# Moving the softmax reciprocal of an attention stage from ScalarE (Ln, Exp) to VectorE (one reciprocal)

## The chip, the cores and the metric

The kernel runs on one core of a Trainium2 chip. The metric is the device time of one launch in microseconds. Before the change the median of three runs is 1562.24 us (1561.48 to 1562.31). The profiled execution is the one of 1561.48 us; its profile spans 1559.7 us from the first to the last instruction, so 1.8 us of it lie outside the span.

## The reference

Two transformer layers on an input of 32 x 256 x 128. Only a piece of the first one matters here, the attention of layer 0, whose softmax runs over the queries (axis 1 of the array cut below is the batch axis):

```python
Q = (x @ Wq.T + bq).reshape(B, S, H, dk)          # B 32, S 256, H 16, dk 8
K = (x @ Wk.T + bk).reshape(B, S, H, dk)
V = (x @ Wv.T + bv).reshape(B, S, H, dk)
scores = jnp.einsum('bqhd,bkhd->hbqk', Q, K)
attn = jax.nn.softmax(scores, axis=1)             # over b, the 32 batches
heads = jnp.einsum('hbqk,bkhd->bqhd', attn, V).reshape(B, S, dm)
```

So for each head, query and key position, 32 values (one for each batch) are exponentiated after their maximum is subtracted, summed, and divided by the sum. The rest of the model (layer norms, a mixture of 8 experts with one choice, a banded attention, a mixture with two choices) is computed by other stages that the change doesn't touch.

## The kernel before

The program runs in stages that are each closed by a barrier of all engines: projections and routing, the attention of layer 0, experts of layer 0, the middle stage, experts of layer 1, the last sums. The change lies in the attention stage alone (L573 to L1021).

That stage handles 64 units, four for each of 16 heads: a unit is one half of the queries by one half of the keys (128 x 128) for all 32 batches. `h` is the head, `j` the quarter, `u = 4h + j` the unit. All loops are unrolled, and the order on each engine is as the code is written. For each unit:

- TensorE (`s1_group`, L718) computes the scores of 16 batches at a time into `pA`, twice. `pA` has one buffer: the next group waits until VectorE has reduced the last one (`b_red`).
- VectorE (`group_max`, L830, and `unit_max`, L837) takes the maximum over the 16 batches of each group, and then over the two groups, into `nm`.
- ScalarE (`high_part`, L911) and GpSimd (`low_part`, L981) split the negated maximum into two bf16 parts `mh` and `ml`.
- TensorE (`s2_group`, L730) computes the scores again, four batches at a time into two buffers `pB`, with the maximum subtracted by two matmuls against an identity. ScalarE exponentiates each group into `Ex` (L942), which holds four units.
- VectorE (`half_sum`, L844) sums `Ex` over the batches, in two halves, into `Z`. `Z` has two buffers.
- ScalarE (`inverse`, L926) forms R = exp(-ln Z) with two ACTIVATEs.
- GpSimd (L1010) multiplies `Ex` by R into `En`, which lies in the room of `V` and has two buffers; this is called the normalisation of a unit below. It then issues one indirect DMA that scatters rows for the experts.
- TensorE (`pv_group`, L747) multiplies the normalised weights with the values into `pO`, and ScalarE copies that out (`evac`, L917).

The engines work on different units at a time. TensorE's body of unit u issues the scores of unit u+2, the second scores of unit u and the value matmuls of unit u-3. VectorE's body of unit u is: first group maximum of u+2, first half sum of u-1, second group maximum of u+2, unit maximum of u+2, second half sum of u-1. ScalarE's body of u has eight exponentials, and after the second of them `inverse(u - 2)`.

Of the kernel before, what the change touches and what calls it, by code (L numbers as in the profile page):

```python
# [4 lines left out]
F32 = mybir.dt.float32  # L5
# [3 lines left out]
ALU = mybir.AluOpType  # L9
ACT = mybir.ActivationFunctionType  # L10
AX = mybir.AxisListType

P = 128
# [6 lines left out]
H = 16  # L20
# [42 lines left out]
def is_last(t, n):  # L63
    return isinstance(t, int) and t == n - 1
# [7 lines left out]
def started(t, k):  # L72

    return not isinstance(t, int) or t >= k


def chain(eng, sem, base):

    state = [0]

    def link(ins):
        state[0] += 1
        ins.then_inc(sem, 1)
        eng.wait_ge(sem, base + state[0])
    return link
# [21 lines left out]
def layer_kernel(nc, x, Wq, bq, Wk, bk, Wv, bv, Wo, bo, gate0_w, gate0_b, w1_0, b1_0, w2_0, b2_0,  # L107
# [23 lines left out]
    with ctx:  # L131
        def sb(name, shape, dt=F32, c=ctx):
            return c.enter_context(nc.sbuf_tensor(name, shape, dt))
# [4 lines left out]
        def sem(name):  # L138
            return ctx.enter_context(nc.semaphore(name))
# [433 lines left out]
        with ExitStack() as ph:  # L573
# [8 lines left out]
            Ex = sb("Ex", [P, 4, P, B], F32, ph)  # L582
# [3 lines left out]
            En = V[:].rearrange("p h n d -> p (h n d)").rearrange("p (s b q) -> p s b q", s=2, b=B)  # L586
            mh = sb("mh", [P, 4, P], BF16, ph)
            ml = sb("ml", [P, 4, P], BF16, ph)
            Z = sb("Z", [P, 2, P], F32, ph)
            R = sb("R", [P, 2, P], F32, ph)  # L590
            Oev = sb("Oev", [P, 2, NBG, P], F32, ph)

# [26 lines left out]
            b_s2 = sem("b_s2")  # L619
            b_exp = sem("b_exp")  # L620
            b_sum = sem("b_sum")
            b_ln = sem("b_ln")
            b_r = sem("b_r")
            b_norm = sem("b_norm")
            b_vh = [sem("b_vh0"), sem("b_vh1")]
# [4 lines left out]
            b_idx = sem("b_idx")  # L630
            b_sc = [sem("b_sc0"), sem("b_sc1")]
            LOADS = 2 * NPART * 16
            INV_AT = 1

            room = Ex[:, 0, :, :].rearrange("p q b -> p (q b)")[:, 0:3 * NB0 * E + E * NS * TOPK]
            pad_fill, pad_tags, pad_rows, pad_copies, pads_written, table_parts = blocks("r0", 0, rows0, T, xs0_d, eb0, bs0, NB0, room, ph)
# [191 lines left out]
            @block.vector  # L828
            def _(dve):
                def group_max(u, g):  # L830
                    dve.wait_ge(b_s1, NM * u + g + 1)
                    if g == 0 and u >= 1:
                        dve.wait_ge(b_nm, u)
                    dve.tensor_reduce(mg[:, :, g], pA[:].rearrange("p b q -> p q b"),  # L834
                                      AX.X, ALU.max).then_inc(b_red, 1)

                def unit_max(u, j):  # L837

                    dve.wait_ge(b_red, NM * u + NM)
                    if u >= 4:  # L840
                        dve.wait_ge(b_m, u - 3)
                    dve.tensor_reduce(nm[:, j, :], mg[:], AX.X, ALU.max, negate=True).then_inc(b_nm, 1)

                def half_sum(v, j, i):  # L844

                    dve.wait_ge(b_exp, NBG * v + NBG)
                    if i == 0 and v >= 2:
                        dve.wait_ge(b_r, v - 1)
                    q = slice(i * P // 2, (i + 1) * P // 2)
                    dve.tensor_reduce(Z[:, j % 2, q], Ex[:, j, q, :], AX.X, ALU.add).then_inc(b_sum, 1)  # L850

                def body(h, s):
                    for j in range(4):
                        u = 4 * h + j
                        more = j < 2 or not is_last(h, H)
                        v, vj = u - 1, (j + 3) % 4
                        summed = j > 0 or started(h, 1)

                        if more:
                            group_max(u + 2, 0)  # L860
                        if summed:
                            half_sum(v, vj, 0)
                        if more:
                            group_max(u + 2, 1)
                            unit_max(u + 2, (j + 2) % 4)
                        if summed:
                            half_sum(v, vj, 1)

                def choose_rows():

                    link = chain(dve, b_rt, 0)
                    link(dve.tensor_reduce(rowm[:], lg0[:], AX.X, ALU.max))
                    link(dve.tensor_tensor(oh, lg0[:], rowm[:].unsqueeze(2).broadcast_to([P, NS, E]), ALU.is_equal))
                    link(dve.tensor_tensor(oh, oh, prio[:].unsqueeze(1).broadcast_to([P, NS, E]), ALU.mult))
                    link(dve.tensor_reduce(rowm[:], oh, AX.X, ALU.max))
                    dve.tensor_tensor(oh, oh, rowm[:].unsqueeze(2).broadcast_to([P, NS, E]), ALU.is_equal)\
                       .then_inc(b_hit, 1)
                    dve.wait_ge(b_cnt, 1)
                    link(dve.tensor_copy(total[:], pB[0:NS, 0, 0, 0:E]))
                    dve.tensor_tensor(before, below[0:NS, 0:NS].unsqueeze(2).broadcast_to([NS, NS, E]),  # L880
                                      total[:].unsqueeze(1).broadcast_to([NS, NS, E]), ALU.mult).then_inc(b_before, 1)
                    dve.wait_ge(b_cnt, 2)
                    dve.tensor_tensor(rows0[:], pB[:, 0, 1, 0:E], region[:], ALU.add)
                    link(dve.tensor_tensor(rk, pB[:, 1, :, :].rearrange("p b q -> p (b q)")
                                           .rearrange("p (n e) -> p n e", e=E),
                                           region[:].unsqueeze(1).broadcast_to([P, NS, E]), ALU.add))
                    link(dve.tensor_tensor(rk, oh, rk, ALU.mult))
                    link(dve.tensor_reduce(rowf[:], rk, AX.X, ALU.add))
                    dve.tensor_copy(row0[:], rowf[:]).then_inc(b_row, 1)

                dve.memset(pO[:], 0.0).then_inc(b_z, 1)
                choose_rows()
                parts = table_parts(dve)
                parts[0]()
                for u in range(2):
                    for g in range(NM):
                        group_max(u, g)
                    unit_max(u, u)
                sweep(H, body)
                last = 4 * H - 1  # L900
                half_sum(last, 3, 0)
                half_sum(last, 3, 1)
                dve.wait_ge(b_norm, 4 * H - 3)
                for part in parts[1:]:
                    part()
                dve.wait_ge(c_s, 16 * SMALL)
                dve.tensor_tensor(b2x[:], b2x[:], bo_bc[:].unsqueeze(1).broadcast_to([P, E, D]), ALU.add)

            @block.scalar
            def _(act):  # L910
# [12 lines left out]
                    g = slice(half * NBG // 2, (half + 1) * NBG // 2)  # L923
                    act.copy(Oev[:, qh, g, :], pO[:, g, :]).then_inc(b_oev, 1)

                def inverse(v, j):  # L926

                    act.wait_ge(b_sum, 2 * v + 2)
                    act.activation(Z[:, j % 2, :], Z[:, j % 2, :], ACT.Ln).then_inc(b_ln, 1)
                    if v >= 2:  # L930
                        act.wait_ge(b_norm, v - 1)
                    act.wait_ge(b_ln, v + 1)
                    act.activation(R[:, j % 2, :], Z[:, j % 2, :], ACT.Exp, scale=-1.0).then_inc(b_r, 1)  # L933

                def body(h, s):
                    for j in range(4):
                        u = 4 * h + j
                        if started(h, 1):
                            act.wait_ge(b_norm, u - 3)
                        for g in range(NBG):  # L940
                            act.wait_ge(b_s2, NBG * u + g + 1)
                            act.activation(Ex[:, j, :, BG * g:BG * (g + 1)],  # L942
                                           pB[:, g % 2, :, :].rearrange("p b q -> p q b"),
                                           ACT.Exp).then_inc(b_exp, 1)
                            if g == INV_AT and u >= 2:
                                inverse(u - 2, (j + 2) % 4)
                            if g == 5 and j % 2 == 0 and started(h, 1):
                                evac(h - 1, j // 2, 0)
                            if g == 6 and (j < 2 or not is_last(h, H)):
                                high_part(u + 2, (j + 2) % 4)  # L950
                        if j == 1:
                            if started(h, 2):
                                act.wait_ge(b_sc[s], 32 * (h - s))
                            act.copy(idx[:, s, :], row0[:, bass.ds(h * SUB, SUB)]).then_inc(b_idx, 1)
                        if j % 2 == 0 and started(h, 1):
                            evac(h - 1, j // 2, 1)
# [9 lines left out]
                act.wait_ge(b_qk[0][0], LOADS)  # L966
                store_v(act, VPART * len(V_AT))
                act.wait_ge(b_row, 1)
                nc.scalar.preload_act_table_set("natural_log_exp_and_others")
                high_part(0, 0)  # L970
                high_part(1, 1)
                sweep(H, body)
                inverse(4 * H - 2, 2)
                inverse(4 * H - 1, 3)
                for qh in range(2):
                    evac(H - 1, qh, 0)
                    evac(H - 1, qh, 1)
# [283 lines left out]
        with ExitStack() as ph:  # L1261
# [29 lines left out]
            v = first_w[:, 8 * TT:9 * TT].rearrange("p (j d) -> p j d", d=D)  # L1291
# [642 lines left out]
```

## Time and profile before

| what | value |
|---|---|
| median of the runs | 1562.24 us |
| the profiled execution's own time | 1561.48 us |
| span of its profile | 1559.7 us |
| busy share of the span: TensorE, VectorE, ScalarE, GpSimd | 89%, 69%, 48%, 67% |
| attention stage: first group maximum to the next stage's first matmul | 112.4 to 768.5 us |
| mean granted TensorE clock | 0.952 |

Busy shares are means over stages with different limits. In the slices of the page the attention stage is the part from the fourth to about the nineteenth slice: TensorE and VectorE both show a 9 there, GpSimd a 9, ScalarE a 6. The profile's chain of waits reaches only through the last stage, 2% of the span, so it says nothing on attention; for that the timelines, the groups of instructions with the idle time before them and the busy time by stretch have to be read.

### The profile page before, as it was taken

Reading aid. Unit: us, or ns where it says so; the run is one execution under the profiler, and the core shown is the slowest. Engines: PE = TensorE matmul, PEld = TensorE weight load, DVE = VectorE, ACT = ScalarE, POOL = GpSimd, SP = SyncE. Lnnn points to the kernel's source line nnn. Section 1 sums busy time; section 2 is a strip of 40 time slices with the busy share of each in tenths; the row PEclk is TensorE's granted clock in tenths of the full one; section 3 lists DMA queues with packets and bytes.
Section 4 is the critical chain, followed back from the end, with each engine's and each line's share of the span. In section 5 each row is a group of like instructions: output and inputs, shape, how many; then the busy total and the mean of one; then the engine's idle time right before and its main releaser. Section 6 shows DMA issues by size and latency. Waiting matters only on the chain. (4 is left out here: it accounts for less than half of the span.)

```text
span 1559.7 us, 41742 instructions
## 1 busy us (share of the span) xinstructions
PE 1388.5 (89%) x14844; PEld 1080.5 (69%) x14845; DVE 1068.8 (69%) x1847; ACT 754.0 (48%) x1694; POOL 1046.1 (67%) x763
## 2 busy tenths in 40 slices
PE   7858999999999999999499977998999699999960
PEld 5635666666666666665399975876677599999960
DVE  5648999999999999997765544765844433333329
ACT  7814666666666666666144433543343344444430
POOL 6725999999999999999444434467877444444430
PEclk9969999999999999999699997999999899999995
DMA  7975333333333333322245522011111122222228
GB/s 225 301 212 147 78 91 90 91 89 92 90 89 90 89 90 89 90 59 100 76 142 169 158 87 82 28 42 49 47 45 46 39 70 66 66 66 66 68 77 289
DMA packets 112207, 155.18 MB, mean 99 GB/s; under 512 B 17856, under 2 KB 85696, under 8 KB 107200
## 3 DMA queue, kind: packets, MB, share of 16 engines
q1 hardware_dynamic: 78496, 106.64, 25.3%
q0 software_dynamic: 13344, 27.92, 5.4%
q10 hardware_dynamic: 20224, 18.65, 3.8%
q8 instruction: 97, 1.59, 0.4%
q14 instruction: 46, 0.38, 0.1%
HBM read 95.33 MB, written 57.82 MB: 98 GB/s over the span
## 5 line engine op out<-in xcount | busy, mean ns | idle before, releaser
L1010 POOL TENSOR_TENSOR V<-Ex,R 128x4096 f32<-128x4096 f32 x64 | 478.0, 7468 | 39.2 <-ACT R L933 39.1
L942 ACT ACTIVATE Ex<-pB 128x512 f32<-128x512 f32 x512 | 305.8, 597 | 231.1 <-PE pB L741 214.7
L834 DVE TENSOR_REDUCE mg<-pA 128x128 f32<-128x2048 f32 x128 | 292.8, 2287 | 28.7 <-PE pA L724 28.7
L850 DVE TENSOR_REDUCE Z<-Ex 128x64 f32<-128x2048 f32 x128 | 291.0, 2276 | 7.1 <-ACT Ex L942 7.1
L1095 POOL DMA_INDIRECT y_d<-x1yb,x1xb x136 | 131.6, 968 | 151.2 <-DVE x1yb L1232 144.7
L736 PE MATMUL pB<-mh,identb 128*128 128x512 bf16 x512 | 196.4, 384 | 0.2
L736 PE MATMUL pB<-ml,identb 128*128 128x512 bf16 x512 | 193.4, 378 | 0.0
L751 PE MATMUL pO<-V,Vh 128*8 128x128 f32 x4096 | 161.2, 278 | 15.4 <-POOL V L1010 15.3
L1772 POOL DMA_INDIRECT xs_d<-d_xn,d_idx x128 | 131.0, 1023 | 42.1 <-issue 35.3
L1232 DVE COPY x1yb<-x1pY 128x128 f32<-128x128 f32 x136 | 39.7, 292 | 160.9 <-PE x1pY L1129 160.9
L1118 PE MATMUL x1pU<-x1xT,x1w1s 128*128 128x128 f32 x1088 | 145.1, 276 | 0.2 <-ACT x1xT L1156 0.2
L1129 PE MATMUL x1pY<-w,x1hT 128*128 x1088 | 143.7, 275 | 0.0
L1095 POOL DMA_INDIRECT y_d<-x0yb,x0xb x72 | 68.9, 958 | 99.6 <-DVE x0yb L1229 99.3
L1118 PEld LDWEIGHTS x1pU<-x1xT,x1w1s 128*128 128x128 f32 x1088 | 132.2, 192 | 1.3 <-ACT x1xT L1156 0.5
L1129 PEld LDWEIGHTS x1pY<-w,x1hT 128*128 128x128 f32 x1088 | 132.5, 192 | 0.1
L1168 ACT ACTIVATE x1hT<-x1pU 128x512 f32<-128x512 f32 x136 | 81.2, 597 | 88.6 <-PE x1pU L1118 87.8
L741 PEld LDWEIGHTS pB<-qk 72*128 72x128 bf16 x1024 | 78.5, 96 | 61.1
L741 PEld LDWEIGHTS pB<-w 72*128 72x128 bf16 x1024 | 78.5, 97 | 61.2
L751 PEld LDWEIGHTS pO<-V,Vh 128*8 128x8 f32 x4096 | 88.2, 90 | 43.4 <-POOL V L1010 16.8
L741 PE MATMUL pB<-qk 72*128 72x128 bf16 x1024 | 99.2, 218 | 0.0
L741 PE MATMUL pB<-w 72*128 72x128 bf16 x1024 | 99.2, 218 | 0.0
L1118 PE MATMUL x0pU<-x0xT,x0w1s 128*128 128x128 f32 x576 | 78.4, 280 | 1.6 <-ACT x0xT L1156 0.9
(267 smaller groups left out, 2505.1 us busy)
## 6 DMA issues: line engine op xcount, KB each, us to landing
w<-qs_d SPq DMA_DIRECT2D x48, 192.0 KB
w<-ks_d SPq DMA_DIRECT2D x48, 192.0 KB
qk<-qs_d SPq DMA_DIRECT2D x48, 192.0 KB
qk<-ks_d SPq DMA_DIRECT2D x48, 192.0 KB
x1xb<-xs_d SPq DMA_DIRECT2D x136, 64.5 KB
f_ye<-y_d SPq DMA_DIRECT2D x16, 512.0 KB, 4.8
qs_d<-parts SPq DMA_DIRECT2D x16, 384.0 KB, 2.7
ks_d<-parts SPq DMA_DIRECT2D x16, 384.0 KB, 2.9
```

The lines of the kernel that those rows point to most:

```text
L736: nc.tensor.matmul(pB[:, g % 2, :, :], identb[:], m[:, j, :].unsqueeze(1).broadcast_to([P, BG, P]), start=(i == 0), stop=False, skip_group ...
L741: ins = nc.tensor.matmul(pB[:, g % 2, c, :], qk[s][:, 1, kc * HT + tok:kc * HT + tok + P], qk[s][:, 0, qh * HT + tok:qh * HT + tok + P], s ...
L751: ins = nc.tensor.matmul(pO[32 * c:32 * c + DK, g, :], Vh[:, s, kc * B + BG * g + c, :], En[:, j % 2, BG * g + c, :], start=(kc == 0 and g ...
L834: dve.tensor_reduce(mg[:, :, g], pA[:].rearrange("p b q -> p q b"), AX.X, ALU.max).then_inc(b_red, 1)
L850: dve.tensor_reduce(Z[:, j % 2, q], Ex[:, j, q, :], AX.X, ALU.add).then_inc(b_sum, 1)
L942: act.activation(Ex[:, j, :, BG * g:BG * (g + 1)], pB[:, g % 2, :, :].rearrange("p b q -> p q b"), ACT.Exp).then_inc(b_exp, 1)
L1010: pool.tensor_tensor(En[:, j % 2, :, :].rearrange("p b q -> p q b"), Ex[:, j, :, :], R[:, j % 2, :].unsqueeze(2).broadcast_to([P, P, B]), ...
L1095: pool.indirect_dma_start(out=y, out_offset=bass.IndirectOffsetOnAxis(xb[:, q, D:DR].bitcast(U32), 0), in_=yb[:, q, :], in_offset=None).th ...
L1118: ins = nc.tensor.matmul(pU[q % 2][:, c // 2, c % 2 * P:(c % 2 + 1) * P], w1s[:, q % 4, c * P:(c + 1) * P], xT[:, q % 2, :], start=True, s ...
L1129: ins = nc.tensor.matmul(pY[q % 2][:].unsqueeze(1), hT[:, q % 2, c, :], w2L[:, bass.ds(e, 1), c, :], start=(c == 0), stop=(c == HC - 1))
L1168: ins = act.activation(hT[:, q % 2, :, :].rearrange("p (a c) t -> p a (c t)", a=2), pU[q % 2][:, :, 0:2 * P], ACT.Silu)
L1772: pool.indirect_dma_start(out=xs1_d, out_offset=bass.IndirectOffsetOnAxis(idx[:, i, n:n + 1], 0), in_=xn[:, n, :], in_offset=None).then_in ...
```

## The change

ScalarE loses `inverse`, both its ACTIVATEs and the hand-written load of an activation table that holds both functions. VectorE gets an `inverse` of one RECIPROCAL, placed right after the second half sum of the same unit. It waits for VectorE's own two half sums (`b_sum`) and for the normalisation of two units before (`b_norm`), which frees R's buffer. `Z` shrinks to one buffer; its reuse waits for the reciprocal before (`b_r`), an instruction of the same engine. GpSimd's and TensorE's instructions stay as they are.

```diff
-            Z = sb("Z", [P, 2, P], F32, ph)
+            Z = sb("Z", [P, P], F32, ph)
...
                 def half_sum(v, j, i):
 
                     dve.wait_ge(b_exp, NBG * v + NBG)
-                    if i == 0 and v >= 2:
-                        dve.wait_ge(b_r, v - 1)
+                    if i == 0 and (not isinstance(v, int) or v >= 1):
+                        dve.wait_ge(b_r, v)
                     q = slice(i * P // 2, (i + 1) * P // 2)
-                    dve.tensor_reduce(Z[:, j % 2, q], Ex[:, j, q, :], AX.X, ALU.add).then_inc(b_sum, 1)
+                    dve.tensor_reduce(Z[:, q], Ex[:, j, q, :], AX.X, ALU.add).then_inc(b_sum, 1)
+
+                def inverse(v, j):
+                    dve.wait_ge(b_sum, 2 * v + 2)
+                    if not isinstance(v, int) or v >= 2:
+                        dve.wait_ge(b_norm, v - 1)
+                    dve.reciprocal(R[:, j % 2, :], Z[:]).then_inc(b_r, 1)
...
                         if summed:
                             half_sum(v, vj, 1)
+                            inverse(v, vj)
...
                 half_sum(last, 3, 0)
                 half_sum(last, 3, 1)
+                inverse(last, 3)
...
-                def inverse(v, j):
-
-                    act.wait_ge(b_sum, 2 * v + 2)
-                    act.activation(Z[:, j % 2, :], Z[:, j % 2, :], ACT.Ln).then_inc(b_ln, 1)
-                    if v >= 2:
-                        act.wait_ge(b_norm, v - 1)
-                    act.wait_ge(b_ln, v + 1)
-                    act.activation(R[:, j % 2, :], Z[:, j % 2, :], ACT.Exp, scale=-1.0).then_inc(b_r, 1)
...
-                            if g == INV_AT and u >= 2:
-                                inverse(u - 2, (j + 2) % 4)
...
-                nc.scalar.preload_act_table_set("natural_log_exp_and_others")
...
-                inverse(4 * H - 2, 2)
-                inverse(4 * H - 1, 3)
```

VectorE, in the middle of the attention stage, one body and the start of the next. `mg` takes a group maximum, `nm` the unit maximum, `Z` a half sum. Before:

```order
L834 TENSOR_REDUCE mg<-pA 128x128 [waits b_nm,b_s1]
L850 TENSOR_REDUCE Z<-Ex 128x64 [waits b_r,b_exp]
L834 TENSOR_REDUCE mg<-pA 128x128 [waits b_s1]
L842 TENSOR_REDUCE nm<-mg 128x128 [waits b_m,b_red]
L850 TENSOR_REDUCE Z<-Ex 128x64 [waits b_exp]
L834 TENSOR_REDUCE mg<-pA 128x128 [waits b_nm,b_s1]
```

VectorE at the same place of the changed kernel (its line numbers are two lower up to the half sum):

```order
L832 TENSOR_REDUCE mg<-pA 128x128 [waits b_nm,b_s1]
L848 TENSOR_REDUCE Z<-Ex 128x64 [waits b_r,b_exp]
L832 TENSOR_REDUCE mg<-pA 128x128 [waits b_s1]
L840 TENSOR_REDUCE nm<-mg 128x128 [waits b_m,b_red]
L848 TENSOR_REDUCE Z<-Ex 128x64 [waits b_exp]
L854 RECIPROCAL R<-Z 128x128 [waits b_norm,b_sum]
L832 TENSOR_REDUCE mg<-pA 128x128 [waits b_nm,b_s1]
```

Between the second half sum and the first group maximum of the next body stands one more instruction, with a wait on the half sum just ahead of it.

ScalarE in the same stretch, one body before (`Ex` is written by the exponentials, `mh` is the high part of the maximum):

```order
L942 ACTIVATE Ex<-pB 128x128x4 [waits b_s2,b_norm]
L942 ACTIVATE Ex<-pB 128x128x4 [waits b_s2]
L929 ACTIVATE Z<-Z 128x128 [waits b_sum]
L933 ACTIVATE R<-Z 128x128 [waits b_ln,b_norm]
L942 ACTIVATE Ex<-pB 128x128x4 [waits b_s2] x5
L915 CAST mh<-nm 128x128 [waits b_s2,b_nm]
L942 ACTIVATE Ex<-pB 128x128x4 [waits b_s2]
L942 ACTIVATE Ex<-pB 128x128x4 [waits b_s2,b_norm]
```

ScalarE in the changed kernel:

```order
L939 ACTIVATE Ex<-pB 128x128x4 [waits b_s2,b_norm]
L939 ACTIVATE Ex<-pB 128x128x4 [waits b_s2] x6
L921 CAST mh<-nm 128x128 [waits b_s2,b_nm]
L939 ACTIVATE Ex<-pB 128x128x4 [waits b_s2]
L939 ACTIVATE Ex<-pB 128x128x4 [waits b_s2,b_norm]
```

The two ACTIVATEs behind the second exponential are gone, and nothing takes their place.

## Rows read from the trace of the kernel before

**Rows 1.** Busy time by stretch: start-up of attention, its steady part, its end.

```profile
138.10:172.85 34.75, 32.73 (x435) 21.73 (x434) 34.61 (x20) 21.33 (x45) 31.88 (x16) 1.00 0.40 106
185.05:718.18 533.13, 533.13 (x7921) 357.13 (x7920) 511.30 (x275) 325.08 (x674) 491.08 (x166) 1.00 0.35 86
718.18:768.47 50.29, 28.71 (x473) 18.00 (x472) 42.13 (x36) 17.43 (x36) 40.81 (x11) 0.84 0.29 99
```

**Rows 2.** Groups of instructions, 185 to 718 us: busy, mean ns | idle before, releaser.

```profile
L1010 POOL TENSOR_TENSOR V<-Ex,R 128x4096 f32<-128x4096 f32 x56 | 419.1, 7483 | 37.8 <-ACT R L933 37.8
...
L834 DVE TENSOR_REDUCE mg<-pA 128x128 f32<-128x2048 f32 x110 | 251.6, 2287 | 20.0 <-PE pA L724 20.0
...
L724 PE MATMUL pA<-qk 72*128 72x128 bf16 x896 | 59.8, 220 | 0.0
...
L983 POOL TENSOR_TENSOR ml<-nm,mh 128x128 bf16<-128x128 f32 x55 | 24.1, 438 | 1.6
```

**Rows 3.** Timeline of VectorE, steady part: start us, us, instruction, idle before.

```profile
301.37 2.29 DVE L834 TENSOR_REDUCE mg<-pA 128x128 f32<-128x2048 f32 x1 [0.36 <-PE pA L724]
...
308.42 2.27 DVE L850 TENSOR_REDUCE Z<-Ex 128x64 f32<-128x2048 f32 x1
311.06 2.29 DVE L834 TENSOR_REDUCE mg<-pA 128x128 f32<-128x2048 f32 x1 [0.36 <-PE pA L724]
```

**Rows 4.** Timeline of ScalarE and GpSimd at the same place.

```profile
308.42 0.31 ACT L933 ACTIVATE R<-Z 128x128 f32<-128x128 f32 x1
...
308.87 7.46 POOL L1010 TENSOR_TENSOR V<-Ex,R 128x4096 f32<-128x4096 f32 x1 [0.69 <-ACT R L933]
```

**Rows 5.** Timeline of VectorE, start-up, before the value matmuls have begun.

```profile
138.10 2.28 DVE L834 TENSOR_REDUCE mg<-pA 128x128 f32<-128x2048 f32 x1
140.42 0.42 DVE L842 TENSOR_REDUCE nm<-mg 128x128 f32<-128x256 f32 x1
140.75 2.28 DVE L850 TENSOR_REDUCE Z<-Ex 128x64 f32<-128x2048 f32 x1
142.95 2.28 DVE L834 TENSOR_REDUCE mg<-pA 128x128 f32<-128x2048 f32 x1
...
147.34 2.28 DVE L834 TENSOR_REDUCE mg<-pA 128x128 f32<-128x2048 f32 x1
...
165.81 2.28 DVE L834 TENSOR_REDUCE mg<-pA 128x128 f32<-128x2048 f32 x1
```

**Rows 6.** The only reciprocal before (last stage), and two tensor-tensor forms beside it.

```profile
1517.57 0.55 DVE L1867 RECIPROCAL f_gate<-f_gate 128x64 f32<-128x64 f32 x1
1518.16 0.23 DVE L1868 TENSOR_TENSOR f_gate<-f_low,f_gate 128x64 f32<-128x64 f32 x1
...
L1655 DVE TENSOR_TENSOR b2x<-b2x 128x128 f32<-128x128 f32 x4 | 1.2, 292 | 0.1
```

**Rows 7.** Timeline of GpSimd at the start-up: two normalisations in a row.

```profile
144.91 7.37 POOL L1010 TENSOR_TENSOR V<-Ex,R 128x4096 f32<-128x4096 f32 x1
...
153.79 7.48 POOL L1010 TENSOR_TENSOR V<-Ex,R 128x4096 f32<-128x4096 f32 x1
```

**Rows 8.** Timeline at the end: VectorE's last group maximum, and the last normalisations.

```profile
718.18 2.29 DVE L834 TENSOR_REDUCE mg<-pA 128x128 f32<-128x2048 f32 x1 [0.36 <-PE pA L724]
...
724.94 7.40 POOL L1010 TENSOR_TENSOR V<-Ex,R 128x4096 f32<-128x4096 f32 x1
...
751.28 7.15 POOL L1010 TENSOR_TENSOR V<-Ex,R 128x4096 f32<-128x4096 f32 x1
```

**Rows 9.** VectorE's last work in the stage, and the next stage's first matmul.

```profile
743.46 5.66 DVE L529 TENSOR_TENSOR r0cnt<-rows,region 128x8 f32<-128x8 f32 x1
...
751.66 6.79 DVE L533 COPY r0end<-r0nblk 128x8 f32<-128x8 f32 x1
...
766.94 1.22 DVE L907 TENSOR_TENSOR b2x<-b2x,bo_bc 128x1024 f32<-128x1024 f32 x1
...
768.47 4.42 PE L192 MATMUL x0pU<-identb 128*128 128x512 bf16 x10 [6.38 <-PEq L573]
```

More of the change, by code:

```diff
@@ L621, in layer_kernel @@
             b_sum = sem("b_sum")
-            b_ln = sem("b_ln")
             b_r = sem("b_r")
@@ L632, in layer_kernel @@
             LOADS = 2 * NPART * 16
-            INV_AT = 1
             room = Ex[:, 0, :, :].rearrange("p q b -> p (q b)")[:, 0:3 * NB0 * E + E * NS * TOPK]
```

## The prediction

> **What bounds the kernel now.** The chain of waits ends in the last stage and doesn't reach attention, so I began with busy time by stretch. In the steady part of attention TensorE is busy for all of its 533.13 us, VectorE for 511.30, GpSimd for 491.08 and ScalarE for 325.08 [rows 1]. The groups confirm it: TensorE's score matmuls show no idle time before them, while VectorE idles 20.0 us ahead of the group maximum and GpSimd 37.8 us ahead of the normalisation [rows 2]. The stretch holds 110 group maxima, two for each unit, so 55 units: 533.13 / 55 = 9.693 us for each. TensorE sets that pace.
>
> How close is VectorE behind? Its idle time is 20.0 / 55 = 0.36 us a unit [rows 2], in one place: the second group maximum, which waits for scores [rows 3]. Durations can't simply be added, since VectorE starts the next independent instruction some 0.09 us before the modelled end of the last one. The start-up gives the true floor, because there the value matmuls haven't begun and VectorE waits for nobody: its second group maxima start at 138.10, 147.34, and 165.81 [rows 5], three units in 27.71 us, or 9.237 us a unit. So VectorE's slack in the steady part is 9.693 - 9.237 = 0.456 us a unit. GpSimd's own floor is 153.79 - 144.91 = 8.88 us [rows 7], and ScalarE is far from any bound.
>
> **The change part by part.**
>
> ScalarE loses two ACTIVATEs a unit, the second 0.31 us long [rows 4]. It was busy 325 of 533 us [rows 1], and TensorE, the only one that could be paid by a faster ScalarE, waits for nobody. Worth nothing. The table load that goes stood before the first unit, in front of work that waits for VectorE's first maxima: nothing.
>
> GpSimd gets R earlier. Now it starts 0.69 us late because R comes late [rows 4]; that is not on the path in the steady part, as TensorE doesn't wait for it. It matters at the end only, below.
>
> VectorE gets 64 reciprocals of 128 x 128. The trace has one reciprocal, of 128 x 64, 0.55 us [rows 6]. The tensor-tensor operations beside it took 0.23 us for 64 elements and 0.29 us for 128, so one of them is 0.16 us fixed and 1 ns an element [rows 6]. If the reciprocal has the same fixed part, 0.55 - 0.16 = 0.39 us is for 64 elements, 6.1 ns each, and 128 take 0.16 + 0.79 = 0.95 us. I take that. The low end: all that it takes beyond a tensor-tensor is fixed, 0.29 + (0.55 - 0.23) = 0.61 us. The high end: it simply doubles, 1.10 us.
>
> The Trainium skill (VectorE: DVE Perf Modes, Walkthrough: the 8-slice pipeline in each mode) says that the reciprocal is an iterative divide with a repeat count of 8. Read as 8 cycles of 0.96 GHz an element, an estimate, 64 elements would take 533 ns and the fixed 0.16 us, 0.69 us in all; the trace's 0.55 us speaks against it. By that rule 128 would take 1.07 + 0.16 = 1.23 us, and the time below would be some 17 us longer.
>
> What a reciprocal adds to VectorE's pace: it depends on the half sum ahead of it, so that must finish first. A dependent instruction behind a reduction starts 2.32 us after it (138.10 to 140.42), an independent one 2.20 us (140.75 to 142.95) [rows 5]: 0.12 us more. The group maximum behind it is independent and starts about 0.09 us before its end, as in 140.42 + 0.42 against 140.75 [rows 5]. Together 0.12 + 0.95 - 0.09 = 0.98 us. VectorE's floor becomes 9.237 + 0.98 = 10.22 us, above TensorE's 9.693: the bound changes engine, and 0.456 of the 0.98 us is hidden by the idle time.
>
> Does anything else stop VectorE? The wait on `b_norm` asks for the normalisation of two units before. Count from the start T of a second group maximum. The second half sum starts at T + 2.65 (138.10 to 140.75) [rows 5], the reciprocal at T + 4.97 and ends at T + 5.92. GpSimd's multiply starts 0.14 us after R is there (308.42 + 0.31 to 308.87) [rows 4], at T + 6.07. With its own 8.88 us it is ready again at T + 14.95, when the next reciprocal, 10.22 us on, ends at T + 16.14. So GpSimd waits for R, the normalisation asked for is long done, and the wait costs nothing. `b_r`, for the single Z, is VectorE's own earlier instruction: nothing. TensorE, at 9.693 us of work in 10.22, will wait some 0.53 us a unit for the group maximum that frees `pA`. Its scores are still done ahead of need, as VectorE has a half sum of 2.2 us between two group maxima and the 16 matmuls take less.
>
> The sum. The last group maximum stands at 718.18 [rows 8], 60 units behind the one at 138.10. After the change it stands at 138.10 + 60 x 10.22 = 751.3 us, 33.1 us later. (The same by parts: 57 units at 0.53, and the first three, which had no idle time, at 0.98.) From there GpSimd sets the end: the normalisation of unit 60 starts 724.94 - 718.18 = 6.76 us behind it now [rows 8], and 6.07 after: 0.7 us back. The three behind it follow one another at GpSimd's own pace, until the last starts at 751.28 [rows 8]. VectorE's closing instructions follow the normalisations, since its copy of 8 elements took 6.79 us and ended when the last multiply did (751.28 + 7.15 = 758.43, 751.66 + 6.79 = 758.45) [rows 8, 9]; its last one ends at 768.16, and the next stage begins at 768.47 [rows 9]. That chain moves as a whole. The last reciprocal stands in front of it and has room, for the tensor-tensor behind it stalled 5.66 us anyway [rows 9]. In all 33.1 - 0.7 = 32.4 us. The profiled execution's 1561.48 becomes 1593.9 us; the median of the runs is 0.76 above it: 1594.6 us.
>
> At the low end of the reciprocal (0.61 us) the floor is 9.88 us, and the sum 60 x 9.88 - 580.1 - 0.7 = +12 us: 1574 us. At the high end (1.10) it is 10.37 us, +41 us: 1604 us.
>
> **The rivals.**
>
> First, the reciprocal fits into VectorE's slack, the side of "not slower". It decides below 0.456 - 0.03 = 0.42 us: TensorE then keeps its 9.693 us, the first units lose at most 1.8 us and the end gains 0.7, so 1561 to 1563 us. Against it stands that half the elements already took 0.55 us [rows 6]. For it: a single sample, from another stage.
>
> Second, VectorE and GpSimd get in each other's way. Two tiny VectorE instructions took 5.66 and 6.79 us while GpSimd multiplied, and the second ended with the multiply [rows 8, 9]. If the reciprocal is shut out in the same way, what counts is whether it falls into GpSimd's work. By the sum above GpSimd ends its multiply, DMA and low part at T + 14.95 - 10.22 = T + 4.73, and the reciprocal starts at T + 4.97. The margin is 0.24 us, and held up once, the pair falls into step, since the multiply waits for the reciprocal. If it is missed each time and the reciprocal waits for a whole low part (438 ns [rows 2]), 60 x 0.44 = 26 us come on top: 1621 us. If it waited for a whole multiply, GpSimd's cycle would be 8.88 and the reciprocal, 9.9 us, still under VectorE's.
>
> The Trainium skill (SBUF — State Buffer, Who interferes with whom) gives a rule for it: a VectorE instruction with one SBUF input outside the two-port modes does not contend with GpSimd. By it this rival is void; the copy of 8 elements is of the kind that the page counts as two-port, so the trace agrees, and doesn't show a reciprocal.
>
> Third, TensorE's clock falls because it now idles. In the start-up it was busy 32.73 of 34.75 us, 94%, and granted 1.00, that is 2.4 GHz; the forecast is 95%. At the end, busy 57%, it was 0.84 [rows 1]. At half clock its unit would double, some 580 us more. The start-up row speaks plainly against it.
>
> Fourth, the reciprocal's size is off to either end: 1574 to 1588, or 1600 to 1604 us.
>
> **How the numbers follow.** Forecast (0.9 to 1.0 us a reciprocal, VectorE the bound): 0.74. Size off: 0.09 each way. Blocked by GpSimd: 0.04. Clock: 0.01. Fits into the slack: 0.03. All but the last are slower, by more than 0.2% (3.1 us, about what a measurement of this kernel can tell from no change). So slower 0.96, same 0.03, faster 0.01. The range goes from the low end of the reciprocal to its high end: 1575 to 1605 us.
>
> **What would show it.** Right: 64 rows of a reciprocal of 128 x 128 at about 0.95 us; VectorE's second group maxima 10.22 us apart with no idle time before them; idle time on TensorE ahead of the scores, released by the group maximum, some 0.5 us a unit; GpSimd waiting for VectorE's R about 1.2 us a unit; the next stage starting near 801 us; everything behind shifted and of the same length. Wrong: second group maxima still 9.69 us apart (it fits), a reciprocal whose time varies with GpSimd's work (they block each other), a granted clock below 1.00 in the stretch (clock), or VectorE waiting on `b_norm`.

## The result

The changed kernel takes 1592.8 us (median of 4 runs, 1589.63 to 1595.75) against 1562.28 us (4 runs, 1561.48 to 1566.22). The ratio is 1.0184, with a 95% interval of 1.0166 to 1.0202: slower by 26 to 32 us. The forecast was 1594.6 us, in a range of 1575 to 1605. (The softmax runs over the 32 batches, as `axis=1` of the scores says, and not over the queries: the kernel's maxima and sums reduce the batch axis.) Times of later comparisons are against the kernel before on the same chip; from here "period" is the distance between two second group maxima of VectorE, one unit apart.

VectorE's timeline in the steady part of the changed kernel answers to [rows 3, 5] (start us, us, instruction, idle before):

```profile
305.01 2.28 DVE L832 TENSOR_REDUCE mg<-pA 128x128 f32<-128x2048 f32 x1
307.33 0.42 DVE L840 TENSOR_REDUCE nm<-mg 128x128 f32<-128x256 f32 x1
307.66 2.27 DVE L848 TENSOR_REDUCE Z<-Ex 128x64 f32<-128x2048 f32 x1
309.97 0.95 DVE L854 RECIPROCAL R<-Z 128x128 f32<-128x128 f32 x1
310.84 2.23 DVE L832 TENSOR_REDUCE mg<-pA 128x128 f32<-128x2048 f32 x1
312.99 2.27 DVE L848 TENSOR_REDUCE Z<-Ex 128x64 f32<-128x2048 f32 x1
315.17 2.28 DVE L832 TENSOR_REDUCE mg<-pA 128x128 f32<-128x2048 f32 x1
```

No row has idle time any more, and the period is 315.17 - 305.01 = 10.16 us, where it was 9.69 [rows 3]. The groups of the steady part, 185 to 745 us (busy, mean ns | idle before, releaser), answer to [rows 2]:

```profile
L1002 POOL TENSOR_TENSOR V<-Ex,R 128x4096 f32<-128x4096 f32 x56 | 416.5, 7437 | 67.5 <-DVE R L854 67.5
...
L832 DVE TENSOR_REDUCE mg<-pA 128x128 f32<-128x2048 f32 x111 | 250.2, 2254 | 0.0
...
L722 PE MATMUL pA<-w 72*128 72x128 bf16 x896 | 59.7, 220 | 11.2 <-DVE mg L832 11.2
L722 PE MATMUL pA<-qk 72*128 72x128 bf16 x868 | 58.0, 220 | 10.8 <-DVE mg L832 10.8
...
L854 DVE RECIPROCAL R<-Z 128x128 f32<-128x128 f32 x55 | 52.4, 953 | 1.9
```

The wait has changed sides. VectorE idled 20.0 us for TensorE's scores; now TensorE idles 11.2 + 10.8 = 22.0 us for VectorE's group maximum. GpSimd waits 67.5 us for R instead of 37.8, 1.2 us a unit instead of 0.7. The 1.9 us in front of the 55 reciprocals are the short gap behind the half sum that each depends on (307.66 + 2.27 = 309.93, and the reciprocal starts at 309.97). Over the whole stretch of 60 units, busy time by engine, then granted clock (TensorE first, VectorE third), answers to [rows 1]:

```profile
142.41:752.16 609.75, 582.97 (x8547) 387.70 (x8546) 605.61 (x361) 327.75 (x614) 533.47 (x185) 1.00 0.32 82
```

VectorE is busy 605.61 of 609.75 us, and TensorE's clock is still granted in full (1.00, 2.4 GHz) with 582.97 us busy. The 60 units take 609.75 us against 580.08 (718.18 - 138.10) [rows 5, 8]: 29.67 us more. Here is the end of the stage, VectorE's last group maximum, GpSimd's last normalisations and the next stage's first matmul, which answer to [rows 8, 9]:

```profile
752.16 2.28 DVE L832 TENSOR_REDUCE mg<-pA 128x128 f32<-128x2048 f32 x1
...
758.22 7.38 POOL L1002 TENSOR_TENSOR V<-Ex,R 128x4096 f32<-128x4096 f32 x1 [1.22 <-DVE R L854]
...
784.53 7.16 POOL L1002 TENSOR_TENSOR V<-Ex,R 128x4096 f32<-128x4096 f32 x1
...
801.73 3.80 PE L192 MATMUL x0pU<-identb 128*128 128x512 bf16 x10 [6.73 <-PEq L573]
```

From the last group maximum to the next stage are 49.57 us, against 50.29: 0.72 us back. So attention costs 29.67 - 0.72 = 28.95 us, inside the interval of the runs.

The rest doesn't belong to the change, though one pair of profiles could make one think so. The first profile of the changed kernel reaches its point 142.41 us after a start that took 138.10 before, and its later stages take 787.2 us instead of 791.2. The first two experiments settle that.

### The profile page after: what moved, and what is told of

The parts are those of the page before. It is cut to its first block and busy times, and to the rows that moved or that the text cites. A ratio compares the mean times of both kernels' runs of the same rounds, so it can differ in the third digit from the quotient of the medians.

```text
span 1588.9 us, 41679 instructions
## 1 busy us (share of the span) xinstructions
PE 1391.6 (88%) x14844; PEld 1079.3 (68%) x14845; DVE 1119.5 (70%) x1911; ACT 725.7 (46%) x1565; POOL 1043.7 (66%) x763
## 5 line engine op out<-in xcount | busy, mean ns | idle before, releaser
L832 DVE TENSOR_REDUCE mg<-pA 128x128 f32<-128x2048 f32 x128 | 288.8, 2256 | 8.4 <-PE pA L722 8.4
L722 PE MATMUL pA<-w 72*128 72x128 bf16 x1024 | 68.2, 220 | 16.6 <-DVE mg L832 16.6
```

## Experiments

**1 and 2. Both kernels profiled again**, unchanged.

> The kernel before, word for word, profiled once more. In the first pair of profiles the changed kernel reached the second group maximum of VectorE's body 1 at 142.41 us against 138.10, all of it before attention, and its stages behind attention were 4.1 us shorter (787.2 against 791.2), in code that the change leaves alone. Theory: both are scatter from one execution to the next. Then this profile also differs from the first by some microseconds in those two stretches, and by nothing (under 0.1 us) between the group maxima 60 units apart (580.08 us). Rival: they belong to the change; then this profile repeats 138.1 and 791.2 within 1 us.

> The changed kernel, word for word, profiled once more. Scatter theory: the two outer stretches again differ by some microseconds from the first profile of it (142.4 and 787.2), the 60 units between the group maxima take 609.75 us again. Rival (belongs to the change): 142.4 and 787.2 within 1 us.

| profile | up to the group maximum of body 1 | 60 units | to the next stage | the rest |
|---|---|---|---|---|
| before, first | 138.10 | 580.08 | 50.29 | 791.23 |
| before, again | 141.22 | 580.08 | 50.32 | 786.78 |
| changed, first | 142.41 | 609.75 | 49.57 | 787.17 |
| changed, again | 138.81 | 609.78 | 49.69 | 789.12 |

All in us. The outer stretches move by 2.0 to 4.5 us from one execution of the same kernel to the next; what lies between is the same to 0.03 us, and the end to 0.12 us. It is scatter. So each experiment below is read by its 60 units first, where 0.05 us a unit can be seen, and by the runs second.

**3. A second reciprocal.**

```diff
+                    dve.reciprocal(R2[:], Z[:])
                     dve.reciprocal(R[:, j % 2, :], Z[:]).then_inc(b_r, 1)
```

> A second reciprocal of 128 x 128 of the same Z into a spare tile stands in front of the real one. Theory (VectorE paces attention, each instruction of it counts in full): the second starts 0.87 us behind the first, the period goes from 10.163 to 11.03 us, 60 units bring 52 us, the time is 1645 us, ratio 1.053 to before. Rival (the pace comes from the hand-over to GpSimd or the single Z, not from VectorE's work; GpSimd waits 1.2 us a unit for R): under half of it, 1593 to 1615 us.

Measured: 1641.53 us, ratio 1.0486 (1.0468 to 1.0503). VectorE's timeline at the start-up:

```profile
140.44 2.28 DVE L833 TENSOR_REDUCE mg<-pA 128x128 f32<-128x2048 f32 x1
...
145.40 0.95 DVE L855 RECIPROCAL R<-Z 128x128 f32<-128x128 f32 x1
146.27 0.90 DVE L856 RECIPROCAL R<-Z 128x128 f32<-128x128 f32 x1
147.08 2.23 DVE L833 TENSOR_REDUCE mg<-pA 128x128 f32<-128x2048 f32 x1
151.42 2.28 DVE L833 TENSOR_REDUCE mg<-pA 128x128 f32<-128x2048 f32 x1
```

The period is 10.975 us (658.50 us for 60), 0.812 more than with one. VectorE's work passes through in full, so the rival is out. But a reciprocal costs 0.81 us where I had taken 0.87: the instruction behind a reciprocal, be it a second one (0.90 against 0.95) or a group maximum (2.23 against 2.28), takes some 0.05 us less.

**4. A reciprocal of 32 columns.**

```diff
-                    dve.reciprocal(R[:, j % 2, :], Z[:]).then_inc(b_r, 1)
+                    dve.reciprocal(R[:, j % 2, 0:32], Z[:, 0:32]).then_inc(b_r, 1)
```

> The reciprocal takes only 32 of the 128 columns of Z; the rest of R keeps ones that were written once, so a part of the normalisation is left out of the computation. Everything else, waits included, is as in the changed kernel. Theory: 0.16 + 32 x 0.0061 = 0.36 us, below the 0.42 us that VectorE has free, so TensorE paces again at 9.693 us a unit and the time is 1561 to 1563 us, ratio 1.000. Rival (the place and the waits of the reciprocal cost, whatever its length): a period of 9.9 us or more and 1575 us or more.

Measured: 1561.17 us, ratio 0.9985 (0.9972 to 0.9997); 60 units in 580.40 us, 9.693 us each in the steady part. VectorE's timeline, start-up and steady part:

```profile
138.93 2.28 DVE L832 TENSOR_REDUCE mg<-pA 128x128 f32<-128x2048 f32 x1
...
148.49 2.28 DVE L832 TENSOR_REDUCE mg<-pA 128x128 f32<-128x2048 f32 x1
...
302.51 2.29 DVE L832 TENSOR_REDUCE mg<-pA 128x128 f32<-128x2048 f32 x1
...
312.21 2.29 DVE L832 TENSOR_REDUCE mg<-pA 128x128 f32<-128x2048 f32 x1
```

The same place and the same waits cost nothing in the steady part once the instruction is short; over the 60 units they cost 0.3 us, all in the start-up. The end is 1.2 us shorter (49.06 us), since R comes earlier there. In the first nine periods, where VectorE paces, the period is 9.563 us: a reciprocal of 32 columns adds 9.563 - 9.237 = 0.326 us, one of 128 adds 10.163 - 9.237 = 0.926. From these two lengths follow 6.25 ns a column and 0.126 us besides.

**5. No inverse at all.**

```diff
-                            inverse(v, vj)
...
-                        pool.wait_ge(b_r, u + 1)
+                        pool.wait_ge(b_sum, 2 * u + 2)
```

VectorE's first half sum waits for the half sums of the unit before (`b_sum`) instead of `b_r`.

> No inverse anywhere: R keeps ones that were written once, GpSimd waits for the half sums (b_sum) in place of b_r, so the division by the sum is left out of the computation. This is the change's relief alone: ScalarE without its two ACTIVATEs, an early start for GpSimd, and nothing new on VectorE. Theory (TensorE paces at 9.693 us and waits for nobody): 580.1 us between the group maxima 60 units apart, the stage's end up to 1.7 us nearer, ratio 0.998 to 1.000, that is 1560 to 1563 us. Rival (a freer ScalarE lets TensorE run faster, so the change had a gain that the reciprocal ate): a period below 9.6 us and less than 1557 us.

Measured: 1561.10 us, ratio 0.9991 (0.9981 to 1.0001); 60 units in 580.09 us, the end 48.98 us. All that the change takes off ScalarE and gives to GpSimd is worth 1.3 us, and all of that lies at the end (with the reciprocal, which delays R, it was 0.7). TensorE didn't run a hundredth of a microsecond faster a unit. There was no gain for the reciprocal to eat.

**6. The reciprocal one instruction later.**

```diff
                             group_max(u + 2, 0)
+                        if u >= 2:
+                            inverse(u - 2, (j + 2) % 4)
                         if summed:
                             half_sum(v, vj, 0)
...
-                            inverse(v, vj)
```

> The reciprocal stands one instruction later, behind the next body's first group maximum, so that it no longer waits for the half sum just ahead of it. Theory (of the 0.926 us that it adds a unit, 0.12 is the wait for the half sum): the period falls from 10.163 to 10.05 us, 60 units give back 6.9 us, and the end loses up to 2.1 us because R comes later: 4 to 7 us less than the changed kernel, ratio 1.014 to 1.016 to before. Rival (the later R makes the normalisation late for TensorE's value matmuls, by 0.4 us a unit, and that becomes the pace): period 10.16 us or more, ratio 1.018 or more.

Measured: 1600.22 us, ratio 1.0240 (1.0225 to 1.0255), slower than the changed kernel: the theory as I had put it missed, and period and ratio came out as the rival had them. Its cause was another, though. VectorE's timeline shows where the time went:

```profile
301.05 2.28 DVE L832 TENSOR_REDUCE mg<-pA 128x128 f32<-128x2048 f32 x1
303.25 0.94 DVE L854 RECIPROCAL R<-Z 128x128 f32<-128x128 f32 x1
304.30 2.29 DVE L848 TENSOR_REDUCE Z<-Ex 128x64 f32<-128x2048 f32 x1
306.50 2.28 DVE L832 TENSOR_REDUCE mg<-pA 128x128 f32<-128x2048 f32 x1
...
316.79 2.28 DVE L832 TENSOR_REDUCE mg<-pA 128x128 f32<-128x2048 f32 x1
```

The wait for the half sum ahead is gone, but the half sum behind now overwrites the single Z that the reciprocal reads. It starts 1.05 us behind the reciprocal instead of 0.87, and the 0.05 us of grace is lost too (2.29). The period is 10.29 us. The late R did make TensorE wait for GpSimd, 0.5 us a unit:

```profile
PE pO L749 <- POOL V L1004: 23.2, 45, 0.8
```

In the steady part VectorE still shows no idle time, so that wait took the place of TensorE's wait for the group maximum and isn't the pace, as run 9 confirms. Only the start-up has idle time on VectorE: 1.19 us in front of a group maximum that waits for TensorE's scores, and later 0.47 us in front of a half sum.

**7. Two buffers of Z, the reciprocal where the change puts it.** `Z` is `[P, 2, P]` again, with the wait for `b_r` of two units before.

> The changed kernel with two buffers of Z and the old wait of the first half sum (b_r of two units before). Theory: the wait on the single Z is for VectorE's own earlier instruction and costs nothing, period 10.163 us, ratio 1.018. Rival: it costs part of the time; then the period falls by 0.05 us or more, and the time by 3 us or more.

Measured: 1591.17 us, ratio 1.0187 (1.0172 to 1.0202); 60 units in 609.77 us. The single Z costs nothing in that place.

**8. The last two normalisations on VectorE**, in the kernel before.

```diff
+                for v in (4 * H - 2, 4 * H - 1):
...
+                    dve.tensor_tensor(En[:, v % 2, :, :].rearrange("p b q -> p q b"), Ex[:, v % 4, :, :],
+                                      R[:, v % 2, :].unsqueeze(2).broadcast_to([P, P, B]),
+                                      ALU.mult).then_inc(b_norm, 1)
...
+                        if u < 4 * H - 2:
```

> The kernel before, with the last two of the 64 normalisations done by VectorE, which is idle there, in place of GpSimd. It aims below both kernels. Theory: at the stage's end GpSimd's chain of multiplies (7.2 us each) and then VectorE's tables of 9.7 us are the path; on VectorE a multiply of 128 x 4096 takes 4.4 us (4096 at 1 ns and the fixed 0.16), both end at about 752.3 us in the first profile's time instead of 758.4, the tables, none of which is then hidden, take 12.4 us behind it, and the next stage begins 3.4 us earlier: ratio 0.998. Rival: VectorE and GpSimd wait for each other more than that, or the stores of the attention's output end the stage: ratio 1.000.

Measured: ratio 1.0017 (1.0005 to 1.0028), slightly slower. 60 units take 580.07 us as ever, the end 52.41 instead of 50.3. VectorE's and GpSimd's timeline:

```profile
745.25 14.40 DVE L907 TENSOR_TENSOR V<-Ex,R 128x4096 f32<-128x4096 f32 x2
759.50 0.16 DVE L529 TENSOR_TENSOR r0cnt<-rows,region 128x8 f32<-128x8 f32 x1
```

```profile
745.28 7.76 POOL L1024 DMA_INDIRECT xs_d<-xr,idx  x1 [0.30 <-issue]
```

The two multiplies took 7.06 and 7.20 us on VectorE, not the 4.4 us of my estimate of 1 ns an element. GpSimd isn't why: the second ran while GpSimd did nothing from 753.04 on. Their write goes across the tile; whether that is why was not tried. And with GpSimd's multiplies gone, the tensor-tensor of 8 columns behind took 0.16 us, where it took 5.66 beside one [rows 9].

While the first multiply ran, GpSimd's DMA issue took 7.76 us instead of 1.01. The kernel before has the same on a small scale:

```profile
749.15 1.22 DVE L530 TENSOR_TENSOR Ex<-r0cnt,thr 128x1024 f32<-128x1024 f32 x1
```

```profile
749.25 2.01 POOL L1017 DMA_INDIRECT xs_d<-xr,idx  x1
```

All thirteen profiles have this pair but that of run 8, where GpSimd has no issue left beside that instruction. Of the DMA issues that follow the normalisations, 14 in all profiles together took longer than 1.01 us. Each of the 14 ran beside a tensor-tensor of VectorE and ended 0.7 to 0.9 us behind it; issues beside reductions alone took no more than 1.01.

**9. The reciprocal one later, with two buffers of Z.** Runs 6 and 7 together.

> The reciprocal one instruction later, as in the run before, and two buffers of Z, so that the half sum behind it need not wait for it either. With one Z the wait had only moved: the half sum started 1.05 us behind the reciprocal in place of 0.87, and the period was 10.292 us. Theory (VectorE's own waits, at the half sum ahead and at the one behind, make the difference): the reciprocal costs 0.81 us, the period is 10.05 us, 60 units give back 6.9 us against the changed kernel, a stall of about 1.6 us at the start-up and 0.9 us at the end stay: ratio 1.015 to 1.017 to before. Rival (GpSimd's late multiply, for which TensorE now waits 0.5 us a unit, is the pace): period 10.2 us or more, ratio 1.020 or more.

Measured: 1586.37 us, ratio 1.0150 (1.0119 to 1.0180). VectorE's timeline:

```profile
300.23 2.28 DVE L832 TENSOR_REDUCE mg<-pA 128x128 f32<-128x2048 f32 x1
302.54 0.42 DVE L840 TENSOR_REDUCE nm<-mg 128x128 f32<-128x256 f32 x1
302.88 2.28 DVE L848 TENSOR_REDUCE Z<-Ex 128x64 f32<-128x2048 f32 x1
305.07 2.28 DVE L832 TENSOR_REDUCE mg<-pA 128x128 f32<-128x2048 f32 x1
307.26 0.94 DVE L854 RECIPROCAL R<-Z 128x128 f32<-128x128 f32 x1
308.12 2.23 DVE L848 TENSOR_REDUCE Z<-Ex 128x64 f32<-128x2048 f32 x1
310.27 2.28 DVE L832 TENSOR_REDUCE mg<-pA 128x128 f32<-128x2048 f32 x1
```

Behind each half sum and each first group maximum the next instruction, which doesn't depend on it, now starts 2.15 to 2.20 us later, and the period is 10.042 us (602.51 us for 60). Neither neighbour of the reciprocal waits. That gives 0.12 us a unit back, 7.2 us in 60, of which 1.0 go at the end (50.60 against 49.57). The start-up's stall didn't come back. It is the best of the places tried for this reciprocal, and still 0.35 us a unit above TensorE. One dependent pair is left: the unit maximum starts 2.31 us behind the second group maximum (300.23 to 302.54). Putting the reciprocal between those two was not tried.

**10. A reciprocal of 64 columns**, edited as in 4.

> The reciprocal of 64 of the 128 columns, the rest of R left at ones written once, so a part of the normalisation is left out. By the two lengths so far the reciprocal adds 0.126 us and 6.25 ns a column to VectorE's 9.237 us. Theory (the pace is the larger of VectorE's and TensorE's 9.693 us, and nothing else): 9.237 + 0.126 + 0.400 = 9.763 us a unit, 585.8 us for 60, and waits of TensorE for the group maximum of 0.07 us a unit. Rival (the change of pacemaker costs something by itself when both are near): more than 9.80 us a unit.

Measured in one profile: 9.763 us a unit, 585.78 us for 60. VectorE's timeline:

```profile
302.72 0.55 DVE L854 RECIPROCAL R<-Z 128x64 f32<-128x64 f32 x1
...
307.52 2.28 DVE L832 TENSOR_REDUCE mg<-pA 128x128 f32<-128x2048 f32 x1
...
317.28 2.28 DVE L832 TENSOR_REDUCE mg<-pA 128x128 f32<-128x2048 f32 x1
```

VectorE's floor (its pace where it waits for nobody), 9.237 + 0.126 + 0.400, is the pace to the third decimal, 0.07 us above TensorE's. The periods for 32, 64 and 128 columns follow max(9.693, 9.237 + 0.126 + 0.00625 n). Its two constants were taken from 32 and 128 columns, so 64 is the one that tests it. TensorE's waits for the group maximum, expected at 0.07 us a unit, show only in front of its weight loads, which overlap the matmuls.

**11. VectorE's last addition moved up**, in the kernel before, ahead of the last two half sums.

> The kernel before; only the last operation of VectorE in the stage, an addition of 128 x 1024 (1.22 us) that nothing in the stage needs, stands ahead of the last two half sums, where VectorE is idle. Theory (VectorE's closing operations end the stage): the distance from the last group maximum to the next stage's first matmul falls from 50.3 to 49.1 us, the time by 1.2 us, less than the runs can tell (ratio 0.999). The addition waits there for GpSimd's multiply to end, and that has room. Rival (the stores of the attention's output end the stage): 50.3 us as before.

Measured: ratio 0.9999 (0.9987 to 1.0011). The end took 51.13 us, not 49.1. The addition waited for GpSimd's multiply, as expected, and that wasn't free:

```profile
737.05 7.28 DVE L902 TENSOR_TENSOR b2x<-b2x,bo_bc 128x1024 f32<-128x1024 f32 x1
...
754.56 7.16 POOL L1010 TENSOR_TENSOR V<-Ex,R 128x4096 f32<-128x4096 f32 x1
```

The last normalisation starts 33.9 us behind the last group maximum (754.56 - 720.66) instead of 33.1. GpSimd's DMA issue beside the addition is why: it took 1.79 us instead of 1.01 (743.43 to 745.22, 0.9 us behind the addition's end), as in run 8, and the two multiplies behind it start that much later. And VectorE's last operation now ends at 770.2, 1.6 us ahead of the next stage (771.79), where it was 0.3 before. The last stores of the attention's output were issued until 767.46, 4.3 us ahead; in the kernel before it was 764.39 and 4.1 us. So two ends lie within about a microsecond of each other there, and the other one shows when the first is taken away. That the stores are the second was inferred from these distances and not tested alone.

No version that computes the whole softmax beats the kernel before. Run 4, which leaves out three quarters of the reciprocal, lies 0.03 to 0.28% below it.

## Why the prediction was right, and where it was off

- *TensorE sets the pace at 9.693 us, VectorE has 0.456 us free.* Right. Runs 4 and 5 keep 9.693 us with a short reciprocal and with none, and run 10 shows the pace leave TensorE as soon as VectorE's sum passes it.
- *ScalarE's relief is worth nothing.* Right: run 5.
- *The reciprocal takes 0.95 us* (0.61 to 1.10 as bounds). Right: 64 rows between 952 and 954 ns. The step from one row of 64 columns was the largest unknown of the sum. The split into 0.16 us fixed and 6.1 ns a column held: 353, 553 and 953 ns for 32, 64 and 128 columns are 0.153 us and 6.25 ns a column.
- *It adds 0.98 us to VectorE's pace.* This term of the sum was mis-sized: it added 0.926 us, and the period is 10.163, not 10.22. Its three parts were right: the reciprocal starts 2.31 us behind the half sum, 0.12 more than an independent instruction, takes 0.95, and the group maximum follows 0.87 us behind its start. Missing was the 0.05 us that the instruction behind a reciprocal saves, which run 3 shows twice over. In 60 units it makes 3.4 us: 29.7 measured, 33.1 forecast (0.2 of it from rounding 10.217 to 10.22).
- *TensorE waits some 0.53 us a unit for the group maximum.* The wait and its releaser are right, its size is less: 22.0 us in 55 units are 0.40 us, and the two periods differ by 10.163 - 9.693 = 0.47.
- *GpSimd waits for R, and `b_norm` and the single Z cost nothing.* Right: GpSimd's 1.2 us a unit came as forecast, and run 7 excludes the Z. The Z does cost in another place, though (run 6).
- *0.7 us come back at the end.* Right: 0.72, and 0.63 in the second pair. The normalisation of unit 60 starts 758.22 - 752.16 = 6.06 us behind the last group maximum, 6.07 forecast.
- *VectorE's closing chain ends the stage.* Only half right. It ends 0.3 us ahead of the next stage in both kernels, but run 11 shows that another end stands right behind it. For the change it made no difference, since both follow GpSimd's last multiply.
- *The next stage starts near 801 us.* It did, at 801.73, but by luck in part: this execution was 4.3 us late before attention had reached its steady part, and the second profile has 798.28.
- *1594.6 us.* 1.8 us above the measured 1592.8, and nearer than the sum deserves: it forecast 32.4 us for attention, where 28.95 and 29.07 were measured. The medians of the runs differ by 30.5; the other 1.5 us lie within what the stages outside attention scatter.
- *VectorE and GpSimd block each other* (rival). Out, by rows of the changed kernel's end, where reciprocals fall into GpSimd's multiplies:

```profile
758.22 7.38 POOL L1002 TENSOR_TENSOR V<-Ex,R 128x4096 f32<-128x4096 f32 x1 [1.22 <-DVE R L854]
...
766.71 7.35 POOL L1002 TENSOR_TENSOR V<-Ex,R 128x4096 f32<-128x4096 f32 x1
...
775.19 7.23 POOL L1002 TENSOR_TENSOR V<-Ex,R 128x4096 f32<-128x4096 f32 x1
```

```profile
762.69 0.95 DVE L854 RECIPROCAL R<-Z 128x128 f32<-128x128 f32 x1
...
768.26 0.95 DVE L854 RECIPROCAL R<-Z 128x128 f32<-128x128 f32 x1
...
776.83 0.95 DVE L854 RECIPROCAL R<-Z 128x128 f32<-128x128 f32 x1
777.70 4.67 DVE L529 TENSOR_TENSOR r0cnt<-rows,region 128x8 f32<-128x8 f32 x1
```

All three reciprocals run inside a multiply and take 0.95 us. The tensor-tensor of 8 columns right behind the last takes 4.67 us and ends at 782.37, when the multiply does (782.42). The Trainium skill (SBUF — State Buffer, Who interferes with whom) draws the line there: one SBUF input outside the two-port modes is safe, two inputs are not. The trace agrees on both sides.

- *TensorE's clock falls* (rival). Out: 1.00 with TensorE busy 96% of the stretch.
- *It fits into the slack* (rival). Out, and its point of decision can now be placed: 0.456 = 0.126 + 0.00625 n at 53 columns, an instruction of 0.48 us; I had put it at 0.42. The difference is the 0.05 us of above.

The rule of the Trainium skill (VectorE: DVE Perf Modes, Walkthrough: the 8-slice pipeline in each mode) of a repeat count of 8, read as 8 cycles an element, would have given 17 us more by the prediction's estimate. That reading gives 8.3 ns a column (533 ns for 64), and the slope measured is 6.25 ns, so the measurement decides against it.

## What to carry to other kernels

Before moving work onto an engine, find a stretch where that engine waits for nobody and take its pace there; the difference to the pace that rules is all the room it has, and whatever is above it is paid in full, in every round. An engine relieved gives nothing if the pacemaker doesn't wait for it. And where a chain of dependent instructions has to stand on the busiest engine, put an independent instruction between each pair (0.12 us each here), and check that the buffer behind has a second copy, since a wait taken away in front can come back behind.

## What the runs showed that I had not expected

- The instruction behind a reciprocal is 0.05 us shorter (2.23 against 2.28 us, 0.90 against 0.95).
- A multiply of 128 x 4096 with a write across the tile takes 7.1 to 7.2 us on VectorE, as on GpSimd, up to 1.76 ns an element, where a tensor-tensor of 128 x 1024 took 1.22 us.
- An indirect DMA issue of GpSimd took 7.76 us instead of 1.01 while VectorE multiplied, and 1.79 or 2.01 us beside VectorE's tensor-tensors of 128 x 1024. In every profile but that of run 8 this delays the last normalisation by 1 us.
- The same program's stages outside attention differ by 2.0 to 4.5 us from execution to execution, while 60 units of attention repeat to 0.03 us.
